# A vision tower on one core: the second block's float32 scores as tiles of 64 array rows

**Profile.** The page is one execution under the profiler, slowest core; times in us unless marked ns, Lnnn a source line. Parts: engine busy times, 40 slices in busy tenths (PEclk is TensorE's granted clock), DMA queues, the critical chain, the costliest instruction groups (busy, mean ns, idle before and its releaser), DMA issues.

```text
span 2124.3 us, 49570 instructions
## 1 busy us (share of the span) xinstructions
PE 1967.7 (93%) x17072; PEld 1771.2 (83%) x17072; DVE 1422.9 (67%) x4599; ACT 775.4 (37%) x1921; POOL 595.7 (28%) x1550
## 2 busy tenths in 40 slices
PE   6399994899999999999999999999999999999997
PEld 6399993688888888888888888888888888888886
DVE  7011112588877878787878787877787878788873
ACT  0000001344444444444444444444444444444442
POOL 2000001233333333333333232323333333333331
PEclk9699996799999999999999999999999999999998
DMA  6255531111111111111111111111111111111100
GB/s 253 85 192 186 183 102 48 39 48 48 49 49 45 47 43 50 40 49 44 49 40 50 44 47 48 47 48 47 48 47 48 47 47 49 45 48 48 47 24 10
DMA packets 135109, 134.28 MB, mean 63 GB/s; under 512 B 18433, under 2 KB 129793, under 8 KB 130689
## 3 DMA queue, kind: packets, MB, share of 16 engines
q1 hardware_dynamic: 121250, 121.61, 19.5%
q10 hardware_dynamic: 13632, 9.64, 1.5%
HBM read 53.21 MB, written 19.27 MB: 34 GB/s over the span
## 4 chain that ended last, share of the span: by engine, by line
PE 78%; issue 3%; ACT 2%; DVE 1%; SPq 1%; POOL 0%; DMA 0%; POOLq 0%; DVEq 0%
PE X L599 15%; PE Y L615 10%; PE X L591 9%; PE W L591 9%; PE X L609 8%; PE Z L706 8%; PE X L605 5%; PE W L643 5%; PE W L583 5%; PE Z L716 2%; PE Y L609 2%; ACT ynT L841 1%; PE Z L780 1%; SPq L511 0%; SPq L515 0%
## 5 line engine op out<-in xcount | busy, mean ns | idle before, releaser
L534 POOL TENSOR_TENSOR rstd<-vare,mhalf 98x2 f32<-98x2 f32 x128 | 88.3, 690 | 1093.8 <-DVE vare L984 1093.8
L855 ACT ACTIVATE probs<-Y 98x490 f32<-98x490 f32 (+1 forms) x512 | 247.1, 536 | 201.1 <-PE Y L615 201.1
L1006 DVE TENSOR_REDUCE mx<-X 98x4 f32<-98x784 f32 x192 | 186.6, 972 | 130.1 <-PE X L609 127.4
L543 POOL TENSOR_TENSOR hold<-mhalf 98x1 f32<-98x1 f32 x640 | 143.7, 224 | 390.1 <-ACT probs L855 346.4
L545 POOL TENSOR_SCALAR_AFFINE_SELECT probs<-probs 98x294 f32<-98x294 f32 x512 | 228.3, 446 | 0.0
L706 PE MATMUL Z<-probs,vaug 98*32 98x196 f32 (+1 forms) x3072 | 183.4, 295 | 3.2 <-POOL probs L545 3.2
L599 PE MATMUL X<-xnT,w 97*96 97x196 f32 (+1 forms) x1024 | 185.1, 333 | 0.0
L605 PE MATMUL X<-maskn,ident 98*98 98x196 bf16 (+3 forms) x768 | 127.3, 275 | 54.6 <-issue 30.1
L309 PE MATMUL Y<-weff,xts 128*96 128x192 f32 x768 | 132.2, 334 | 48.5 <-DMA xts<-xt 33.4
L599 PEld LDWEIGHTS X<-xnT,w 97*96 97x96 f32 (+1 forms) x1024 | 169.6, 166 | 5.3
L309 PEld LDWEIGHTS Y<-weff,xts 128*96 128x96 f32 x768 | 128.3, 168 | 49.8 <-issue 48.8
(11 more groups left out here) (127 smaller groups left out, 3878.8 us busy)
## 6 DMA issues: line engine op xcount, KB each, us to landing
xts<-xt SPq DMA_DIRECT2D x32, 1152.0 KB, 5.4
qstack<-qparts SPq DMA_DIRECT2D x384, 73.5 KB, 2.6
kstack<-kparts SPq DMA_DIRECT2D x384, 73.5 KB, 2.6
ha<-h_tokens SPq DMA_DIRECT2D x64, 147.0 KB
out<-res SPq DMA_DIRECT2D x64, 147.0 KB
h_tokens<-hos ACTq DMA_DIRECT2D x128, 72.0 KB
wraw<-wtok SPq DMA_DIRECT2D x5, 576.0 KB, 6.0
w<-t SPq DMA_DIRECT2D x1, 1336.8 KB
```

The source lines that it names most:

```text
L543: nc.gpsimd.tensor_tensor(hold[:, n:n + 1], mhalf[:, 0:1], mhalf[:, 1:2], ALU.subtract)
L855: nc.scalar.activation(probs[:, g, bank, 0:USED[bank]], Y[0:TB, bank, 0:USED[bank]], ACT.Exp).then_inc(sem["cexp"], 1)
L1006: nc.vector.tensor_reduce(mx[:, 1, 4 * g:4 * g + 4].rearrange("p (a b) -> p a b", a=2), X[0:TB, 0:2, 0:2 * T].rearrange("p a (h j) -> p a ...
```

**Starting point.**

- device time, median of 3 runs: 2143.66 us
- lowest and highest run: 2137.91 and 2144.86 us
- span of the profiled execution (first to last instruction): 2124.3 us
- device time of the profiled execution: not listed apart from the three runs
- busy: PE, PEld, DVE, ACT, POOL: 1967.7, 1771.2, 1422.9, 775.4, 595.7 us
- mean granted TensorE clock: 0.963
- share of PE in the chain that ended last: 78%
- busy between 425 and 2000 us: PE, DVE: 1531.42, 1233.60 of 1575 us

**Computes.**

```python
qk = x @ Wqk + bqk                      # x: layer norm of the tokens, 196 x 192
q, k = (qk[..., :192], qk[..., 192:])   # each seen as (tokens, E=3, HD=64)
for e in range(3):
    qe, ke = q[:, :, e], k[:, :, e]
    ve = x @ Wv[e] + bv[e]
    if e == 0:
        qe = conv1d(qe, conv_w, width=3) + conv_b
    if e == 1:
        ke, ve = concat(ke, glob), concat(ve, glob)   # 4 keys behind the last token, all masked
    att = einsum('btd,bsd->bts', qe, ke) * 64 ** -0.5
    att = softmax(where(arange(S) > rows, -inf, att)) # causal
    ys.append(att @ ve)
out = h + (stack(ys) * gate_weights) @ Wp + bp
```

**Change tried.** Expert keys lose their zero padding. `fk01` holds the keys of expert 0 and 1 in partitions 0 to 63 and 64 to 127, as `fq01` holds the queries; `fk2` and `fq2` hold expert 2 in both halves (only the second token block in the upper half). Each score matmul now contracts 64 rows and names the lower or the upper half of the array; neighbours in the program alternate between the halves and write different banks. The projection's columns go to other places in X, the matmuls of expert 2 that `e1_rest` held, which stood between `y2` and `cp`, move into `e1`, ahead of `y2`, and ScalarE copies the keys (now three copies, with one that VectorE made before) ahead of the sums of the first block and the queries (three copies) behind them.

```diff
--- before.py
+++ after.py
@@ -6,6 +6,7 @@
 ALU = mybir.AluOpType
 ACT = mybir.ActivationFunctionType
 AX_X = mybir.AxisListType.X
+AX_XY = mybir.AxisListType.XY
 F32 = mybir.dt.float32
 BF16 = mybir.dt.bfloat16
 
@@ -82,7 +83,7 @@
 
 BANK_USERS = {
     "X": [("b1", B, "maxn", 2), ("a2", A, "k_sum", 1), ("b2", B, "maxn", 4), ("b3", B, "maxn", 6),
-          ("d2", DE, "conv_ready", 3), ("e1", DE, "fmaxn", 3)],
+          ("d2", DE, "conv_ready", 2), ("e1", DE, "fmaxn", 3)],
     "Y": [("f1", F, "fexp", 2), ("c1", C, "cexp", 2), ("c2", C, "cexp", 4), ("c3", C, "cexp", 6),
           ("c4", C, "cexp", 8), ("b4", B, "mT_ready", 1)],
     "Z": [("e2", F, "fmT_ready", 1), ("p", C, "y_read", 2), ("y1", C, "yn_ready", 1)],
@@ -98,7 +99,7 @@
     s_ps=3, maxn=6, m_parts=1, mT_ps=1, mT_ready=1,
     st_ps=4, cexp=8, cmasked=8, pv_done=4, y_ps=1, y_read=2, ynat_ps=1, yn_ready=1, ynT_ps=1, ynT_ready=1, proj_ps=1,
     h2_ready=1, xn2_ready=1, xn2T_ps=1, xn2T_ready=1, f_ps=1, fq_ready=1, fk_ready=1,
-    conv_ready=3, fv_ready=1, logit_in=1, gmax_in=1, gexp=1, top_in=1, texp=1, w_ready=1, fs_ps=1, fmaxn=3, fm_parts=1, fmT_ps=1,
+    conv_ready=2, fv_ready=1, logit_in=1, gmax_in=1, gexp=1, top_in=1, texp=1, w_ready=1, fs_ps=2, fmaxn=3, fm_parts=1, fmT_ps=1,
     fmT_ready=1, fst_ps=1, fexp=2, fmasked=2, comb_ps=1, comb_ready=1, combT_ps=1, combT_ready=1, fin_ps=1, res_ready=1,
     var_ready=1, rstd_ready=1, var2_ready=1, rstd2_ready=1)
 
@@ -221,11 +222,12 @@
         vaug = sb("vaug", [TB, QUAD, 2, HEADS, 2 * HD])
         kstack = sb("kstack", [STACK + PARTS, QUAD, HEADS, T], BF16)
         vf = sb("vf", [TB, 2, 2, E, ED + 1])
-        fkp = sb("fkp", [128, 2, E, T])
+        fk01 = sb("fk01", [128, 2, T])
+        fk2 = sb("fk2", [128, 2, T])
         mpad = sb("mpad", [TB, 2, 2 * PARTS * HEADS], BF16)
         mparts = mpad[:, :, 0:PARTS * HEADS].rearrange("p b (a h) -> p b a h", a=PARTS)
         init = semaphore("init")
-        INITS = 10
+        INITS = 8
 
         wq, wk, wv, wproj, wp = (w97[:, C97[n]].rearrange("p (h n) -> p h n", h=2)
                                  for n in ("wq", "wk", "wv", "wproj", "wp"))
@@ -398,7 +400,7 @@
 
                     ones = [t[DH:DH + 1, :, :] for t in (xnT, xn2T, ynT, combT)]
                     ones += [kstack[STACK:STACK + PARTS, :, :, :], vaug[:, :, :, :, HD:2 * HD], vf[:, :, :, :, ED:ED + 1]]
-                    zeros = [fkp[ED:128, :, 0:E:2, :], fkp[0:ED, :, 1, :], mpad[:, :, :]]
+                    zeros = [mpad[:, :, :]]
                     for n, (t, value) in enumerate([(t, 1.0) for t in ones] + [(t, 0.0) for t in zeros]):
                         if n:
                             pool.wait_ge(init, n)
@@ -621,8 +623,13 @@
                 def f1(st):
                     st.wait_bank(pe, sem, "Y", "f1")
                     k = st.slot(F, 2)
-                    for e in range(E):
-                        key_scores(e, fkp[:, k, e, :], (fq2 if e == 2 else fq01)[:, k, :])
+                    for e, b, rows, q, key in ((0, 0, LOW, fq01, fk01), (1, 0, HIGH, fq01, fk01),
+                                               (0, 1, LOW, fq01, fk01), (1, 1, HIGH, fq01, fk01),
+                                               (2, 0, LOW, fq2, fk2), (2, 1, HIGH, fq2, fk2)):
+                        bank, col = PLACE[e][b]
+                        nc.tensor.matmul(Y[0:TB, bank, col:col + T - b * TB], key[rows, k, b * TB:(b + 1) * TB],
+                                         q[rows, k, b * TB:T], start=(e, b) in ((0, 0), (1, 0)), stop=True,
+                                         skip_group_check=True)
                     wait_ready(pe, st, "fmT_ready", F)
                     for e in range(E):
                         for b, (bank, col) in enumerate(PLACE[e]):
@@ -749,14 +756,12 @@
                 def d2(st):
                     st.wait_bank(pe, sem, "X", "d2")
                     wait_ready(pe, st, "xn2T_ready", DE)
-                    for m in range(3):
-                        widths(X[:, m // 2, (m % 2) * T:(m % 2 + 1) * T], xn2T, fqk, m * 128, 128)
+                    for m, (bank, col) in enumerate(((0, 0), (1, 0), (1, T))):
+                        widths(X[:, bank, col:col + T], xn2T, fqk, m * 128, 128)
                     natural(X[:, 2, :], xn2T, fvg, D + GATE).then_inc(sem["f_ps"], 1)
 
 
-                def f_scores(k, e, q):
-                    add(X[0:TB, e // 2, (e % 2) * T:(e % 2 + 1) * T], q[:, k, TB:T], fkp[:, k, e, :])
-                    return add(X[0:TB, 2, e * TB:(e + 1) * TB], q[:, k, 0:TB], fkp[:, k, e, 0:TB])
+                LOW, HIGH = slice(0, ED), slice(ED, 128)
 
                 def e1(st):
                     st.wait_bank(pe, sem, "X", "e1")
@@ -764,14 +769,20 @@
                     wait_ready(pe, st, "fq_ready", DE)
                     wait_ready(pe, st, "conv_ready", DE)
                     k = st.slot(DE, 2)
-                    mask(X[0:TB, 0, 0:2 * T].rearrange("p (h j) -> p h j", h=2)[:, :, TB:T], maskn16, 2 * TB, True)
-                    mask(X[0:TB, 1, TB:T], maskn16, TB, True)
-                    mask(X[0:TB, 2, 0:3 * TB], maskn16, 3 * TB, True)
-                    for e in range(2):
-                        f_scores(k, e, fq01)
-
-                def e1_rest(st):
-                    f_scores(st.slot(DE, 2), 2, fq2).then_inc(sem["fs_ps"], 1)
+                    first, last, whole = slice(0, TB), slice(TB, T), slice(0, T)
+                    mask(X[0:TB, 0, TB:3 * TB], maskn16, 2 * TB, True)
+                    mask(X[0:TB, 1, TB:4 * TB], maskn16, 3 * TB, True)
+                    mask(X[0:TB, 2, 2 * TB:3 * TB], maskn16, TB, True)
+
+                    for rows, bank, col, q, queries, key, keys in (
+                            (LOW, 0, 0, fq01, last, fk01, whole), (HIGH, 1, 0, fq01, last, fk01, whole),
+                            (LOW, 0, T, fq01, first, fk01, first), (HIGH, 1, T, fq01, first, fk01, first),
+                            (LOW, 2, T, fq2, first, fk2, first), (HIGH, 1, 3 * TB, fq2, last, fk2, last),
+                            (LOW, 2, 3 * TB, fq2, last, fk2, first)):
+                        n = keys.stop - keys.start
+                        mm = add(X[0:TB, bank, col:col + n], q[rows, k, queries], key[rows, k, keys])
+                        if (bank, col) in ((1, 3 * TB), (2, 3 * TB)):
+                            mm.then_inc(sem["fs_ps"], 1)
 
                 def e2(st):
                     st.wait_bank(pe, sem, "Z", "e2")
@@ -830,8 +841,6 @@
                         e1(st)
                     if full[C]:
                         y2(st)
-                    if full[DE]:
-                        e1_rest(st)
                     if full[C]:
                         cp(st)
 
@@ -869,14 +878,18 @@
                          X[0:TB, 2, 0:2 * (D + GATE)].rearrange("p (b n) -> p b n", b=2)[:, :, 0:D]
                          .rearrange("p b (e d) -> p b e d", e=E)).then_inc(sem["fv_ready"], 1)
 
-                def project_f_rest(st):
+                def keys_f(st):
+                    k = st.slot(DE, 2)
+                    copy(fk01[:, k, :], X[:, 1, 0:T])
+                    copy(fk2[0:ED, k, :], X[ED:128, 1, T:2 * T])
+                    copy(fk2[ED:128, k, TB:T], X[ED:128, 1, T + TB:2 * T]).then_inc(sem["fk_ready"], 1)
+
+                def queries_f(st):
                     k = st.slot(DE, 2)
                     scale = ED ** -0.5
-
                     copy(fq01[ED:128, k, :], X[ED:128, 0, 0:T], scale)
-                    copy(fq2[:, k, :], X[:, 1, 0:T], scale).then_inc(sem["fq_ready"], 1)
-                    copy(fkp[ED:128, k, 1, :], X[ED:128, 0, T:2 * T])
-                    copy(fkp[0:ED, k, 2, :], X[ED:128, 1, 0:T]).then_inc(sem["fk_ready"], 1)
+                    copy(fq2[0:ED, k, :], X[0:ED, 1, T:2 * T], scale)
+                    copy(fq2[ED:128, k, TB:T], X[0:ED, 1, T + TB:2 * T], scale).then_inc(sem["fq_ready"], 1)
 
                 def a_parts(st):
                     wait_ready(act, st, "v_ps", A)
@@ -956,10 +969,11 @@
                         turned_in(st, F, "combT_ps", "combT_ready", combT)
                     if full[DE]:
                         project_f(st)
+                        keys_f(st)
                     if full[C]:
                         sums_out(st)
                     if full[DE]:
-                        project_f_rest(st)
+                        queries_f(st)
                     if full[B]:
                         max_rows(st)
                     if full[C]:
@@ -1089,7 +1103,6 @@
                     o.mark(nc.vector.scalar_tensor_tensor(out=conv_t[:, 1:T], in0=q0[:, 0:T - 1],
                                                           scalar=convs[:, 0:1], in1=conv_t[:, 1:T],
                                                           op0=ALU.mult, op1=ALU.add))
-                    nc.vector.tensor_copy(fkp[0:ED, k, 0, :], X[0:ED, 0, T:2 * T]).then_inc(sem["conv_ready"], 1)
                     o.wait()
```

(9 more changed lines are left out.)

**Forecast.** TensorE was taken to bound the steady state, with VectorE setting the pace in one stretch; 64 x 0.35 = 22 us saved, less some 3 us around e1, gave 2124 us, range 2098 to 2148 us.

**After the run.** New time over old: 1.025, so slower.

With the change the kernel takes 2189.44 us (median; 2186.62 to 2191.98), against 2140.78 us for the kernel before in the same comparison: a ratio of 1.025 with a 95% interval of 1.020 to 1.030, 48.7 us slower. The profiled execution took 2191.98 us and spans 2190.2 us.

The account below looks back on a forecast made before the run.

Parts of the forecast that it names:

- two halves of the array would overlap: Score matmuls on TensorE: the halves run at once, so f1 takes about 1.05 us instead of 1.68, all of e1 1.0 us.
- VectorE would let only 0.35 us of f1's gain through: Behind f1: about 0.6 us saved, but VectorE has little idle time before ksum, so about 0.35 us an image comes through.
- the part around e1 would cost almost nothing: In e1, nearly nothing expected: cp starts when it did, y1 perhaps 0.1 us later; some 3 us lost in the total.
- The transposes of the attention sums (`y1`) start 0.11 us later: On ScalarE, three key copies ahead of the sums' read were to push y1 back by perhaps 0.1 us.
- The longer wait for the turned sums ahead of `cp`: Ahead of cp: the 0.17 us wait for ynT grows by half a microsecond, since expert 2 no longer fills it.
- the time is 64 times the change of one undisturbed image: Whole kernel: about 0.35 us saved per image, times 64, gives 22 us, less some 3 us of the e part.
- The rival that was named: Score matmuls: halves do not overlap and y1 comes 0.2 us an image later, about 2156 us; slower overall had chance 0.14.

**Why the prediction was wrong.**

The prediction was 2124 us: 22 us of gain in f1, the scores for the softmax, less 3 us of loss around e1, the scores for the maxima. Measured were 2189.44 us against 2140.78. The main cause of the slowdown is TensorE's clock at the pauses that TensorE makes at the end of each pass of the loop. In 60 steps the time beyond the undisturbed steps rose from 48.6 to 96.2 us, 47.6 us of the 48.7 us measured, while an undisturbed image takes 26.15 us in both kernels. The pauses themselves account for 3.9 us of the 47.6. The spells at half clock that go with them rose from 3.41 us to 10.24 or 13.65 us.

**That two halves of the array would overlap: right.** f1 was forecast at about 1.05 us and takes 1.00 us to the next group (1.61 before), and all scores of e1 were forecast at 1.0 us and take 1.02. "TensorEngine Tiling (Array Packing)" of the Trainium skill says under Key Properties that different tiles can run in parallel; the trace agrees. The same list says "Mode switching requires drain"; that agrees as well with what the trace shows where 64-row matmuls follow others: from the transposes ahead of f1 to f1 it went from 0.38 to 0.47 us, from the masks of e1 to its scores from 0.26 to 0.36 us.

**That VectorE would let only 0.35 us of f1's gain through: too low.** With f1 alone in tiles the step fell by 0.51 us, to 25.64, all that f1 saves (0.61 us) less the drain. From the first row maxima of a step to the end of the key sums, for which the matmuls behind f1 wait, VectorE needed 6.88 us there instead of 7.39: it gave up its 0.37 us of idle time, and one normalisation took 0.71 us instead of 0.91. I had counted only the idle time.

**That the part around e1 would cost almost nothing: wrong by half a microsecond an image.** With f1 back at 128 rows and the rest of the change kept the step was 26.66 us, 0.51 us over before; I had 0.05. From the last attention sums to the projection that ends the step (`cp`), TensorE's timeline adds up. The transposes of the attention sums (`y1`) start 0.11 us later, which was forecast. From them to the masks of e1 it takes 0.25 us more, mostly the 0.29 us wait for the query copies, which moved behind ScalarE's read of the sums and which I did not check against e1. The drain adds 0.10 us, and 0.05 us lie in the rest. The longer wait for the turned sums ahead of `cp` (0.68 us) was forecast, and that `cp` would start no later for it was right in itself. But it leaves unused the 0.5 us that tiles save on expert 2: with its scores back behind the second transposes (`y2`) the wait was 0.16 us and the step 25.81 us. So gain and loss cancel: 0.51 us gained in f1, 0.51 lost around e1.

**The step that failed: that the time is 64 times the change of one undisturbed image.** The sum, 64 x 0.35 us less 3 us, had no term for the clock at the pauses. The rows that I read were of one undisturbed image. The page of before showed a mean clock of 0.963, and 30.1 us of "issue" in front of the masks that follow each pause:

```profile
L605 PE MATMUL X<-maskn,ident 98*98 98x196 bf16 (+3 forms) x768 | 127.3, 275 | 54.6 <-issue 30.1
```

I did not look at what stands behind a pause: f1. The trace of before shows the granted clock at half there for 3.41 us, back at full speed as f1 ends. With the change f1 is in 64-row tiles, and the clock came back only 10.24 to 13.65 us after it fell. This was tested: with f1 alone in tiles the pauses cost 79 us against 48.6, and the kernel took 2142.39 us (ratio 0.998, 0.995 to 1.001), nothing gained from steps that are 0.51 us shorter. And with the rest of the change kept, f1 one matmul after the other with 128 rows gave 2195.61 us, with the clock at half for 1.0 to 3.9 us from the start of f1 at 11 of 12 pauses, while f1 one matmul after the other in the lower 64 rows, nearly as long, gave 2241.94 us and 9.1 to 10.5 us at every pause.

"TensorE: Matmul & The Clock Gate" of the Trainium skill says in Part 1 that the clock is set by how busy TensorE has been of late. The spells start in or just behind pauses of TensorE, which agrees. But the trace has TensorE busy for 3.57 of 3.57 us at half clock with the change. So the busy time in the profile does not tell when the clock returns here; in these traces it returned later where f1 used 64 rows.

**The rival that was named, no overlap at all and a later start of the transposes `y1` for 2156 us, did not happen.** The result lies on its side for another reason.

**What stays open.** Rows are not all that decides. With eight images to a pass of the loop, the kernel before, its f1 still in 128 rows, had spells of 3.41 and 6.83 us, but of 13.65 us at two of its five pauses. With half as many pauses the distance between the two kernels fell from 48.7 to 31.8 us, not in proportion, since one pause cost more in the longer loop. Whether the part around e1 has a share in the clock is open too: with f1 at 128 rows and the rest of the change kept, the pauses cost 21 us more than before, 8 us of it because they were longer; with expert 2 behind `y2` the wait was gone and the pauses cost 12 us less than with the whole change. That fits a share of the longer waits, but its 64-row tiles were not separated from them, and one trace of each kernel is all there is.

**What to carry to other kernels.**

A gain worked out on an undisturbed image must be set beside the places where the kernel is disturbed: look at the granted clock at each regular pause of TensorE, and at which matmuls stand behind it. Packing the small matmuls of f1 into parts of the array saved 0.51 us a step, and with that alone the pauses at the loop's end, behind which f1 stands, cost as much again (30 of 31 us); so what such a change saves must be measured with the pause in it. And work that fills another engine's latency (expert 2 between `y2` and `cp`) should stay there when it gets cheaper: with the change, putting it back gave 28 us.

**What the runs showed of the hardware that was not expected.**

At nearly equal length and with TensorE busy throughout, six float32 score matmuls that contract 128 rows were followed by a granted clock of 1.00 at the pause shown, and the same six in 64 rows by 0.50 for 3.57 us more and most of another 4.50 us. Over the traces of eight kernels the clock stayed at half from the start of f1 for 6.5 to 10.5 us in all 52 spells with 64 rows, and for 0.9 to 3.9 us in 24 of 27 with 128 rows; the other three were 7.6 and, twice, 10.9 us. And the clock fell at 10 of the 12 pauses of the kernel before, though none of them was longer than 2.81 us.
